# One wide matmul for three behind five merges, image order turned round per chunk, image 1 normalised earlier

### What is the reference?

```python
g = (jnp.einsum('bsh,eh->bse', gh, gfc2_w) + gfc2_b).mean(axis=1)
W1m = W1 + jnp.einsum('be,efd->bfd', g, tv_W1)
b1m = b1 + g @ tv_b1
W2m = W2 + jnp.einsum('be,edf->bdf', g, tv_W2)
b2m = b2 + g @ tv_b2
h = jax.nn.relu(jnp.einsum('bsd,bfd->bsf', x, W1m) + b1m[:, None, :])
out = jnp.einsum('bsf,bdf->bsd', h, W2m) + b2m[:, None, :]
res = x + out
mu = res.mean(axis=-1, keepdims=True)
var = res.var(axis=-1, keepdims=True)
return (res - mu) * jax.lax.rsqrt(var + LN_EPS) * lng + lnb
```

### Which lines change?

Three things are changed. `WARM_MERGES` goes from 3 to 1. The images of a chunk are taken in the order 3, 2, 1, 0 in the even chunks up to 12, and 0, 1, 2, 3 otherwise; the last image of a chunk c < 13 is the first of the next, and its outputs stay in the PSUM banks: they are not added to `acc`, and the next chunk's matmuls accumulate on them (13 images, 26 additions fewer). In the last chunk `invert(1)`, `multiply_gain(1)` and `root_of_variance(1)` are placed ahead of the relu and the split of image 3's hidden units. The remaining edits put `image(c, b)` where `b` stood as an index and count the semaphore `added` anew.

```diff
             return min(2 * ADDS * (CHUNKS - 1), 2 * ADDS * c + AHEAD + 2 * ADDS * (b + 1) // B)
+        def image(c, b):
+            return B - 1 - b if c % 2 == 0 and c < CHUNKS - 2 else b
+        def stays(c, b):
+            return b == B - 1 and c < CHUNKS - 3
+        def adds_until(turn):
+            return 2 * (turn - min(turn // B, CHUNKS - 3))
+        def last_added(c, b):
+            for turn in range(B * c + b - 1, -1, -1):
+                if image(turn // B, turn % B) == image(c, b) and not stays(turn // B, turn % B):
+                    return turn
+            return None
         def next_image(c, b):
             return (c, b + 1) if b + 1 < B else (c + 1, 0)
...
             @block.tensor
             def _(pe):
-                WARMING, WARM_MERGES = 8, 3
+                WARMING, WARM_MERGES = 8, 1
                 tok_sample = ident_r[:].unsqueeze(1).to_broadcast([P, 4, P])
                 tv_rest = tv_pool0[:].rearrange("p e d -> p (e d)").rearrange("p (g f) -> p g f", f=P)
...
                     m.then_inc(merge_mm, 1)
                 def hidden_units(c, b):
-                    if c == 0 and b < B - 2:
-                        pe.wait_ge(x2_ld[b], 16)
+                    m_b = image(c, b)
+                    if c == 0 and m_b < B - 2:
+                        pe.wait_ge(x2_ld[m_b], 16)
                     pe.wait_ge(low, first_unit(c) + DC)
                     if B * c + b >= 2:
...
                         pe.wait_ge(pool_low, B * (c - 1) + b + 1)
                     pe.wait_ge(hid_low, B * c + b + 1)
                     for u in range(2):
-                        if 2 * (B * c + b) + u >= 2:
-
-                            pe.wait_ge(added, 2 * (B * c + b) + u - 1)
+                        if c + b and not (b == 0 and stays(c - 1, B - 1)):
+                            pe.wait_ge(added, adds_until(B * c + b - 1) + u + 1)
                         for k in range(2):
                             dc = 2 * u + k
                             if c == 0:
                                 for n in range(2):
-                                    pe.matmul(ps[:, 4 + dc, 0:SE], ident_r[:], x2[b][:, n, dc, :], start=(n == 0), stop=False)
+                                    pe.matmul(ps[:, 4 + dc, 0:SE], ident_r[:], x2[image(c, b)][:, n, dc, :], start=(n == 0), stop=False)
                             for n, (wk, hk) in enumerate(PARTS):
-                                m = pe.matmul(ps[:, 4 + dc, 0:SE], w2[c % 2][:, wk, b, dc * P:(dc + 1) * P],
-                                              hid[:, (B * c + b) % HIDDEN_SLOTS, hk, :], start=(n == 0 and c > 0), stop=(n == 2))
+                                m = pe.matmul(ps[:, 4 + dc, 0:SE], w2[c % 2][:, wk, image(c, b), dc * P:(dc + 1) * P],
+                                              hid[:, (B * c + b) % HIDDEN_SLOTS, hk, :],
+                                              start=(n == 0 and c > 0 and not (b == 0 and stays(c - 1, B - 1))),
+                                              stop=(n == 2 and not stays(c, b)))
                         m.then_inc(ff2_mm, 1)
                 def output_rows(b):
...
                         for k in BEFORE[b] if more else ():
                             high_part(c + 1, k)
                         make_products(before + rest * 3 // 7)
+                        if not more and b == 2:
+                            root_of_variance(1)
                         if more or b + 1 < B:
                             relu(*next_image(c, b))
                         make_products(before + rest * 4 // 7)
...
                         if not more and b == 1:
                             root_of_variance(0)
                             normalise_rows(0)
-                root_of_variance(1)
                 scale_rows(1)
                 root_of_variance(2)
                 scale_rows(2)
...
                 def add_outputs(c, b, u):
                     turn = B * c + b
                     dve.wait_ge(ff2_mm, 2 * turn + u + 1)
-                    if c:
-
-                        dve.wait_ge(added, 2 * (turn - B) + u + 1)
-
-                    before = acc[:, b, 2 * u:2 * u + 2, :] if c else \
+                    b, last = image(c, b), last_added(c, b)
+                    if last is not None:
+                        dve.wait_ge(added, adds_until(last) + u + 1)
+                    before = acc[:, b, 2 * u:2 * u + 2, :] if last is not None else \
                         biases[:, b, CHUNKS + 2 * u:CHUNKS + 2 * u + 2].unsqueeze(2).to_broadcast([P, 2, S])
                     dve.tensor_tensor(acc[:, b, 2 * u:2 * u + 2, :], ps[:, output_banks(u), 0:S], before,
                                       ALU.add).then_inc(added, 1)
...
                     for b in range(B):
                         if (c or b) and (more or b == 0):
                             before = (c, b - 1) if b else (c - 1, B - 1)
-                            for u in range(added_early(*before), 2):
+                            for u in range(added_early(*before), 0 if stays(*before) else 2):
                                 add_outputs(*before, u)
                         for k in BEFORE[b] if more else ():
...
                             begin_sum(*sum_of)
                         for k in BEFORE[b] if more else ():
                             low_part(c + 1, k)
+                        if not more and b == 2:
+                            invert(1)
+                            multiply_gain(1)
                         if more or b + 1 < B:
                             low_hidden(*next_image(c, b))
                         for k in AFTER[b] if more else ():
...
                         if not more:
                             if b == 1:
                                 shift(0)
-                            elif b == 2:
-                                invert(1)
-                                multiply_gain(1)
                             if b < B - 1:
                                 statistics(b)
                 multiply_gain(2)
```

More of the change, by code:

```diff
@@ L1256, in hidden_units @@
                         for dc in range(DC):
-                            m = pe.matmul(ps[:, hidden_bank(b), 0:SE], w1[c % 2][:, wk, dc, b, :], x2[b][:, xk, dc, :],
+                            m = pe.matmul(ps[:, hidden_bank(b), 0:SE], w1[c % 2][:, wk, dc, m_b, :], x2[m_b][:, xk, dc, :],
                                           start=(n == 0), stop=(n == 3 * DC - 1))
@@ L1287, in output_rows @@
                     pe.wait_ge(hid_low, B * c + b + 1)
-                    pe.wait_ge(added, 2 * (B * (c - 1) + b) + 2)
+                    pe.wait_ge(added, adds_until(B * (c - 1) + b + 1))
                     slot = (B * c + b) % HIDDEN_SLOTS
@@ L1292, in output_rows @@
                         if b == 0 and t == 2:
-                            pe.wait_ge(added, 2 * (B * c - 1) + 1)
+                            pe.wait_ge(added, adds_until(B * c - 1) + 1)
                         if b == 1 and t == 0:
-                            pe.wait_ge(added, 2 * B * c)
+                            pe.wait_ge(added, adds_until(B * c))
                         if b == 2:
@@ L1352, in relu @@
                         act.wait_ge(bias_ready, 1)
-                    nc.scalar.activation(units, units, ACT.Relu, bias=biases[:, b, c:c + 1]).then_inc(relu_done, 1)
+                    nc.scalar.activation(units, units, ACT.Relu, bias=biases[:, image(c, b), c:c + 1]).then_inc(relu_done, 1)
                 def high_hidden(c, b):
@@ L1366, in pool_high_part @@
                     if c >= 2:
-                        act.wait_ge(ff2_mm, 2 * (B * (c - 2) + b) + 2)
-                    nc.scalar.copy(w2[c % 2][:, 0, b, W2_D:], sums[c % 2][:, b]).then_inc(pool_high, 1)
+                        at = [image(c - 2, n) for n in range(B)].index(image(c, b))
+                        act.wait_ge(ff2_mm, 2 * (B * (c - 2) + at) + 2)
+                    nc.scalar.copy(w2[c % 2][:, 0, image(c, b), W2_D:], sums[c % 2][:, b]).then_inc(pool_high, 1)
                 def root_of_variance(b):
@@ L1400, in make_products @@
                         nc.scalar.activation(products[:, n // 2 % PRODUCTS, k], tv_pool[tc % 2][:, e], ACT.Copy,
-                                             scale=pool_gates[:, 2 * pair + k, e:e + 1]).then_inc(product_made, 1)
+                                             scale=pool_gates[:, image(tc, 2 * pair + k), e:e + 1]).then_inc(product_made, 1)
                     made = end
@@ L1530, in begin_sum @@
                         total = sums[c % 2][:, b]
-                        dve.scalar_tensor_tensor(total, tv_pool[c % 2][:, e], pool_gates[:, b, e:e + 1],
+                        dve.scalar_tensor_tensor(total, tv_pool[c % 2][:, e], pool_gates[:, image(c, b), e:e + 1],
                                                  total if e else base[c % 2][:, 1, W2_D:], ALU.mult, ALU.add).then_inc(begun, 1)
@@ L1535, in pool_low_part @@
                     dve.wait_ge(pool_high, B * (c - 1) + b + 1)
```

(4 more changed lines are left out.)

### What does the profiler show before the change?

One profiled execution on the slowest core, in us unless ns is written; L12 is line 12 of the kernel. 1 busy time (PEld: TensorE's weight loads), 2 busy tenths in 40 slices (PEclk: granted clock), 3 DMA queues, 4 the chain that ended last, 5 costly groups with the idle time before them and its releaser, 6 DMA issues. The chain is left out here.

```text
span 689.1 us, 12980 instructions; the slowest of 8 cores (684.1 to 689.5 us)
## 1 busy us (share of the span) xinstructions
PE 658.8 (96%) x4655; PEld 592.4 (86%) x4655; DVE 499.7 (73%) x911; ACT 443.0 (64%) x1060; POOL 375.0 (54%) x306
## 2 busy tenths in 40 slices
PE   7989999999999899998999999999999999999993
PEld 4777777777867778798999999999999999999992
DVE  3888584376366454265789889988998899888767
ACT  3468632871476373147777978797879787878742
POOL 1534190324042222028578787877787778877616
PEclk9998999999999799999999999999999999999997
DMA  8800004001200360368755675468546755675124
GB/s 261 261 1 1 1 1 142 1 1 33 74 1 2 100 207 22 110 200 297 240 170 170 219 261 189 163 214 262 199 161 206 263 172 184 209 262 148 56 66 130
DMA packets 25216, 97.52 MB, mean 142 GB/s; under 512 B 3250, under 2 KB 3378, under 8 KB 21826
## 3 DMA queue, kind: packets, MB, share of 16 engines
q1 hardware_dynamic: 25122, 96.67, 42.6%
q10 hardware_dynamic: 32, 0.03, 0.1%
HBM read 89.98 MB, written 6.72 MB: 140 GB/s over the span
## 5 line engine op out<-in xcount | busy, mean ns | idle before, releaser
L1452 POOL TENSOR_TENSOR sums<-sums,products 128x512 f32<-128x512 f32 x210 | 273.7, 1330 | 104.0 <-ACT products L1400 94.7
L1400 ACT ACTIVATE products<-tv_pool,pool_gates 128x256 f32<-128x256 f32 x420 | 187.5, 505 | 0.9 <-DMA tv_pool<-tv_W_pool 0.6
L1244 PE MATMUL ps<-gates,tv 128*128 128x64 f32 x1536 | 182.1, 272 | 2.4 <-DMA tv<-tv_W 2.4
L1244 PEld LDWEIGHTS ps<-gates,tv 128*128 128x128 f32 x1536 | 180.9, 192 | 3.3 <-DMA tv<-tv_W 2.6
L1345 ACT CAST w<-ps 128x512 fp32r<-128x512 f32 x98 | 57.4, 586 | 94.6 <-DVE ps L1492 92.5
L1278 PE MATMUL ps<-hid,w 128*128 128x274 f32 x720 | 106.0, 293 | 0.0
L1278 PEld LDWEIGHTS ps<-hid,w 128*128 128x128 f32 x720 | 96.0, 190 | 0.0
L1497 DVE TENSOR_TENSOR w<-ps,w 128x512 fp32r<-128x512 f32 x98 | 67.3, 686 | 25.0 <-ACT w L1345 24.1
L1515 DVE TENSOR_TENSOR acc<-ps,acc 128x546 f32<-128x546 f32 x112 | 77.8, 714 | 0.1
L1492 DVE TENSOR_TENSOR ps<-ps,base 128x512 f32<-128x512 f32 x98 | 67.3, 688 | 8.2 <-PE ps L1244 8.0
L1531 DVE SCALAR_TENSOR_TENSOR sums<-tv_pool,pool_gates,base 128x256 f32<-128x256 f32 x60 | 60.7, 1048 | 3.0 <-DMA base<-shared_W 3.0
(11 more groups left out here) (174 smaller groups left out, 925.9 us busy)
## 6 DMA issues: line engine op xcount, KB each, us to landing
tv<-tv_W SPq DMA_DIRECT2D x90, 512.0 KB, 7.5
tv_pool<-tv_W_pool SPq DMA_DIRECT2D x16, 1024.0 KB, 6.8
base<-shared_W SPq DMA_DIRECT2D x16, 512.0 KB, 6.1
x_scratch<-xT SPq DMA_DIRECT2D x2, 1096.0 KB, 6.6
x<-x_scratch SPq DMA_DIRECT2D x2, 1096.0 KB, 13.9
v<-w_qkv SPq DMA_DIRECT2D x2, 1024.0 KB, 15.5
tv<-tv_W SPq DMA_DIRECT2D x1, 2048.0 KB, 11.7
raw_patches<-x SPq DMA_DIRECT2D x3, 588.0 KB
```

Source lines behind the costliest of these rows:

```text
L1244: m = pe.matmul(in_bank(c, k)[:, :, n * STRIPE:(n + 1) * STRIPE], lhs, gates[:], start=True, stop=True)
L1400: nc.scalar.activation(products[:, n // 2 % PRODUCTS, k], tv_pool[tc % 2][:, e], ACT.Copy, scale=pool_gates[:, 2 * pair + k, e:e + 1]).the ...
L1452: nc.gpsimd.tensor_tensor(total, total, products[:, m % PRODUCTS], ALU.add).then_inc(pooled, 1)
```

### What were the times without the change?

| | |
|---|---|
| time, median of 3 | 692.53 us |
| the profiled execution's own time | 691.62 us |
| span of its cores, first to last instruction | 684.1 to 689.5 us |
| PE busy in the page's span of 689.1 us | 658.8 us (96%) |
| DVE busy | 499.7 us (73%) |
| ACT busy | 443.0 us (64%) |
| POOL busy | 375.0 us (54%) |
| mean granted TensorE clock of the cores | 0.973 to 0.978 of full speed |

### What was predicted before the run?

The prediction took TensorE to set the time in the feed-forward phase. It summed 2.0 us from fewer wide matmuls in chunk 0 and 0.3 us at the tail to 2.3 us saved, giving 690.2 us, likely between 688.2 and 692.4.

### Faster or slower?

About level: a run takes 0.37% less time than it did.

| | before | after |
|---|---|---|
| time, median of 6 runs each | 692.22 us | 690.05 us |
| ratio after to before, 95% interval | | 0.9963 (0.9953 to 0.9974) |
| the profiled execution's own time | 691.62 us | 690.47 us |
| span of the cores | 684.1 to 689.5 us | 682.0 to 688.5 us |
| DVE busy in the page's span (core 0 before, core 5 after) | 499.7 us | 481.4 us |

The kernel is 0.37% faster; the medians lie 2.2 us apart. VectorE has 26 additions of 0.72 us less, and over the eight cores its busy time fell by 14.8 us; these do not appear in the time. In a few executions of the experiments further down one die or both ran at a lower clock (708 us and more), and the times and ratios given leave those out.

The account below looks back on a forecast made before the run.

Parts of the forecast that it names:

- ten wide matmuls: Chunk 0: one wide matmul in place of three saves about 0.39 us, five times, 2.0 us in all.
- the wait for a load of chunk 1: TensorE's 2.65 us wait at 316.15 us stays as long, since the load should come 2.0 us earlier too.
- The low clock after it stays as well: Behind the chunk 1 load wait, a group still takes 2.50 us instead of 1.89; no change counted.
- Nothing for the 26 additions saved on VectorE: Middle: the saved additions lie beside a full TensorE and no matmul goes with them, so nothing is counted.
- 0.3 us at the tail: Tail: VectorE's last statistics come about 0.9 us sooner, but GpSimd's chain is not shortened; 0.3 us counted.
- a clock that falls in the merging stretch: Merging stretch: seven groups at 2.50 instead of 1.89 us cost 4.3 us, giving 694.5 us; slower by over 0.2%: 0.08.

### Why the prediction came out right in the time, and which of its terms did not

The prediction was 690.2 us, by 2.3 us less work and waiting; measured were 690.05 us, ratio 0.9963 (0.9953 to 0.9974). **The main cause is the one it named: ten wide matmuls (of 512 columns, into an unused bank) fewer on TensorE's own path in chunk 0.** With that edit alone the kernel before took 0.9968 of its time (0.9956 to 0.998), against 0.9963 for the full change; with five wide matmuls behind each of the five merges in place of three it took 1.0049 (1.0033 to 1.0066).

**The size of that term was too small.** It counted 2.0 us, since it took a group of 16 merging matmuls for 1.89 us, the length in its row, and left 0.59 of the 2.48 us between two groups to the three wide matmuls. Both traces show 1.70 us from a group's start to the wide matmul behind it; the row's length reaches 0.19 us past that start. The three had 0.78 us and one alone has 0.32: 0.46 saved each time, 2.3 us in all, and the first output matmuls do start 2.3 us earlier, seen from the first merge, on seven of eight cores (22.3 instead of 24.65 us). The Trainium skill, in "TensorE: Matmul & The Clock Gate", section "Wait — 56ns, not 53.3ns?", gives 215.7 ns from start to start for 512 columns at the full clock; the traces are close to it, with 0.23 us for each one added or taken away.

**That the wait for a load of chunk 1 keeps its length, because the load comes earlier with the merges, was right for this trace.** The load is issued behind the last merge of chunk 0, and that issue moved 2.3 us; the wait went from 1.8 to 2.65 us on the cores before to 1.7 to 2.5 after. The landing is not tied to the issue so firmly, though: with the wide matmuls alone taken out, two cores waited 3.8 and 4.1 us. And the wait is not only for that load: on four cores before, TensorE waited 1.77 us at the same place for VectorE's low part (its share of splitting a merged group), so an earlier load alone could not have closed the gap there.

**"The low clock after it stays as well" missed, and is the step of the prediction that failed outright.** It put nothing for a change of that cost. What the low clock takes behind this wait is no fixed sum. From this merge to the next one a core needs 5.95 us at full clock; it took about 7.5 us on all eight cores of the trace before, and after the change 9.0 to 9.1 on six cores and 5.95 to 5.97 on two. On the slowest core after, core 5, this gave back 1.6 of the 2.3 us. It cannot be put down to the fewer wide matmuls alone: with all three of them, the turned order alone had 8.8 to 9.1 us on four cores and image 1's move alone 9.1 on four. What brings it is the idle gap: with the full change and 8 wide matmuls placed into the gap seven of eight cores were at 5.95 to 5.98 us, and the kernel at 0.9937 (0.9912 to 0.9962) of the time before. The same page of the Trainium skill, in "HAM oscillation — how this bites in real kernels", lays a drop of TensorE's clock to waits between batches of matmuls, and in "What's actually happening" says that the monitor's count runs free of the kernel's start. The filled gap agrees with the first; with the second it fits that one program, the kernel before with five wide matmuls, lost 0 us on four cores, 1.5 on three and 3.1 on one. Why a given core gets one or the other was not settled.

**Nothing for the 26 additions saved on VectorE: nearly right, 0.3 us too little.** TensorE was full over the middle, but one merge in chunk 2 waited for VectorE's low part. The busy row of 500 to 550 us could not show this; the whole stretch from the fourth merge of chunk 1 to the first transposes of the last chunk shortened from 337.1 to 336.8 us on every core with the turned order alone, at a ratio of 0.9988 (0.9979 to 0.9997). So 26 additions of 0.72 us gave 0.3 us in the traces, and 0.8 at the ratio's point.

**0.3 us at the tail: the reason was right, the term should have been zero.** It said that GpSimd's additions for image 2 and the stores behind them set the end. With image 1's normalisation moved alone VectorE's last operation started 1.0 us sooner, the last stores stood where they did, 23.8 us behind the first transposes of the last chunk, and the ratio was 1.0011 (0.9997 to 1.0026).

**The way by which the prediction saw the time go up, a clock that falls in the merging stretch, showed on one core of eight.** Core 0 of the kernel after:

```profile
293.65 0.48 DVE L1556 SCALAR_TENSOR_TENSOR sums<-tv_pool,pool_gates,base 128x256 f32<-128x256 f32 x1 [1.91 <-DMA tv_pool<-tv_W_pool]
```

and the same core's TensorE:

```profile
294.57 1.89 PE L1263 MATMUL ps<-gates,tv 128*128 128x64 f32 x16
297.31 3.06 PE L1277 MATMUL ps<-xT,w 128*128 128x274 f32 x12 [0.84 <-DVE w L1521]
```

VectorE stood behind a load of chunk 1 that it reaches in order; the merges had come sooner and the load had not, so TensorE waited 0.84 us for VectorE. Then its clock fell (12 matmuls in 3.06 us, 1.77 on the other cores). This core had all of the 2.3 us taken from it: its first outputs start at 24.91 us from its first merge, 24.65 before. The clock did not fall for want of wide matmuls, since the six groups ahead of the wait ran at full clock, 1.89 us each; it fell behind a wait. But that wait comes with their removal: with three or five of them VectorE waited for this load on none of the 32 cores traced, and with one, in three kernels, on 11 of 24, by 0.3 to 1.9 us. That the wide matmuls also held the merges back until this load had landed is a second thing they did, which the prediction has no term for.

In sum, on the slowest core of each trace (core 6 before, core 5 after): 2.3 us gained in chunk 0 and 0.2 at the wait, 1.6 lost behind it, 0.3 gained in chunk 2, 0.0 at the end, so 1.3 us from the first merge to the last stores (398.15 to 396.83). The two executions that were profiled lie 1.15 us apart. The medians lie 2.2 us apart, and that the predicted 2.3 us agrees with them is in part luck: 0.3 us too little in chunk 0 and 0.3 too little in chunk 2, 0.3 too much at the end, and nothing for the low clock, which took 1.6 us in the one trace and different sums on different cores.

### What carries over to other kernels?

Filler matmuls on a full TensorE cost their own start-to-start time, whatever they are for: find that time between the starts of neighbours, not from a row's length. A filler keeps the clock up only where TensorE would really be idle; here it stood behind merges that followed each other without a gap, while the gap ahead of the merge 27 us after the phase's first one had none. Before a filler goes, look at the loads behind it: here some cores then stood before one that had always landed in time. Before giving an engine relief, look for the places at which TensorE waits for it, however short, since here the relief brought the 0.3 us of the one such place that it removed; and at the end of a kernel shorten the chain that issues last, here GpSimd's and not VectorE's.

### What did the runs show of the hardware that was not expected?

Behind an idle gap of 1.8 to 3.0 us on TensorE the granted clock fell by steps that cost 0, about 1.5 or 3.1 us on different cores of one execution (the kernel with five wide matmuls), and the length of the gap did not decide which: gaps of 1.77 us were followed by 0 on three cores and by 1.5 on one, one of 2.56 us by 0. An idle stretch of 0.84 us (core 0 after) and one of 1.10 us (core 3 with the gap filled) were followed by a lower clock too; one of 1.34 us (core 5 there) and one of 0.72 us (core 3 after) were not. Over the 315 us from 340 to 655 us, with TensorE busy throughout on all eight cores, the granted clock was 1.00 on each of them in the kernel after.
